# Leaving out the constant products of TensorE behind the branch, in an attention and FP4 feed-forward kernel on eight cores

**Profiler page.** The page is one execution under the profiler, slowest core; times in us unless marked ns, Lnnn a source line. Parts: engine busy times, 40 slices in busy tenths (PEclk is TensorE's granted clock), DMA queues, the critical chain, the costliest instruction groups (busy, mean ns, idle before and its releaser), DMA issues.

```text
span 133.4 us, 2790 instructions; the slowest of 8 cores (125.1 to 133.4 us)
## 1 busy us (share of the span) xinstructions
PE 115.5 (87%) x1040; PEld 72.5 (54%) x1040; DVE 93.0 (70%) x198; ACT 68.2 (51%) x139; POOL 59.4 (45%) x87
## 2 busy tenths in 40 slices
PE   5983799898891999994999999599999999799891
PEld 2541333344571766653686767257766556457670
DVE  4005889999837766795898878856578887776611
ACT  0594836588773534267495864255823563324120
POOL 3320398491340860069127335534365565457500
PEclk9999559999999655899999999869999999999999
DMA  3899984234297012260000000000000000100111
GB/s 57 229 230 247 376 270 103 70 74 137 73 283 296 0 29 70 63 227 1 5 0 0 5 1 2 5 0 0 5 0 0 0 0 7 31 2 0 31 36 36
DMA packets 5667, 10.01 MB, mean 75 GB/s; under 512 B 1024, under 2 KB 3852, under 8 KB 5652
## 3 DMA queue, kind: packets, MB, share of 16 engines
q1 hardware_dynamic: 5652, 9.80, 25.9%
HBM read 7.69 MB, written 0.41 MB: 61 GB/s over the span
## 4 chain that ended last, share of the span: by engine, by line
PE 55%; SPq 14%; DMA 13%; DVE 6%; issue 4%; ACT 3%; POOL 2%; POOLq 0%
PE psum L1044 16%; SPq L259 11%; PE psum L1078 8%; DMA key<-in_keys 8%; PE psum L1013 6%; DMA w_raw<-in_w_up 5%; PE psum L1096 5%; PE psum L1035 5%; PE psum L1119 4%; PE psum L986 3%; PE psum L1003 2%; PE psum L993 2%; DVE x_inv L733 2%; POOL f_shift L331 2%; PE psum L955 1%
## 5 line engine op out<-in xcount | busy, mean ns | idle before, releaser
L704 DVE TENSOR_REDUCE neg_max<-psum 100x1 f32<-100x361 f32 x64 | 31.9, 525 | 5.4 <-PE psum L1096 4.0
L518 ACT ACTIVATE probs<-psum 128x400 f32<-128x400 f32 (+1 forms) x48 | 22.0, 502 | 14.0 <-PE psum L1119 13.6
L955 PE MATMUL psum<-ones 128*128 128x361 f16 x87 | 25.9, 391 | 2.2 <-POOL minus_one L317 1.4
L1096 PE MATMUL psum<-key_stack,query_stack 96*100 96x361 f16 x64 | 23.6, 389 | 3.4 <-DVE neg_max L704 2.9
L1044 PE MATMUL psum<-wgu,x_t 128*100 128x352 f32 x64 | 22.9, 493 | 2.1 <-DVE w_raw L776 1.5
L1119 PE MATMUL psum<-query_stack,key_stack 97*128 97x200 f16 (+1 forms) x96 | 15.1, 261 | 2.3 <-ACT probs L518 1.9
L1096 PEld LDWEIGHTS psum<-key_stack,query_stack 96*100 96x100 f16 x64 | 8.4, 139 | 13.5 <-DVE neg_max L704 11.2
L1044 PEld LDWEIGHTS psum<-wgu,x_t 128*100 128x100 f32 x64 | 10.4, 176 | 8.9 <-issue 3.1
L955 PEld LDWEIGHTS psum<-ones 128*128 128x128 f16 x87 | 10.5, 123 | 7.1 <-issue 2.5
L1119 PEld LDWEIGHTS psum<-query_stack,key_stack 97*128 97x128 f16 (+1 forms) x96 | 8.4, 112 | 8.3 <-ACT probs L518 4.8
L370 POOL TENSOR_TENSOR w_raw<-w_g,w_scale 128x1536 f32<-128x1536 f32 (+1 forms) x3 | 8.2, 2735 | 8.8 <-DVE w_g L751 8.7
(11 more groups left out here) (91 smaller groups left out, 181.3 us busy)
## 6 DMA issues: line engine op xcount, KB each, us to landing
val_ones<-in_values SPq DMA_DIRECT2D x4, 408.0 KB, 8.4
key<-in_keys SPq DMA_DIRECT2D x2, 541.5 KB, 8.9
key_t<-in_keys_t SPq DMA_DIRECT2D x3, 361.0 KB, 10.4
key_stack<-k_hi SPq DMA_DIRECT2D x24, 45.1 KB, 2.0
w_raw<-in_w_gate SPq DMA_DIRECT2D x1, 768.0 KB, 12.0
w_raw<-in_w_up SPq DMA_DIRECT2D x1, 768.0 KB, 7.3
w_raw<-in_w_down SPq DMA_DIRECT2D x1, 704.0 KB, 4.1
mask_t<-in_mask SPq DMA_DIRECT2D x1, 541.5 KB
```

What stands on the lines that cost most here:

```text
L518: nc.scalar.activation(probs[(KT * b + kt) % PROBS][0:rows, j, :, :].rearrange("p g q -> p (g q)"), psum[0:rows, SCORE + n % SCORE_BANKS, ...
L704: nc.vector.tensor_reduce(neg_max[b % 2][:, h:h + 1], psum[0:S, MAXB + (H * b + h) % MAX_BANKS, 0:L], AX.X, ALU.max, negate=True).then_inc ...
L955: nc.tensor.matmul(psum[:, SPARE, 0:L], ones[:, 0:P], ones[:, 0:L], start=True, stop=True)
L1096: last = nc.tensor.matmul(dst, query_stack[0:SPLIT_ROWS, b % STACKS, a, c, :], key_stack[0:SPLIT_ROWS, b % STACKS, a, :], start=True, stop ...
```

**Timings so far.**

| what | before |
|---|---|
| time, median of 3 runs | 133.92 us (133.82 to 134.12) |
| the profiled execution, its own time | 135.25 us |
| its span on the slowest core (core 1) | 133.4 us |
| spans of the eight cores | 125.1 to 133.4 us |
| mean granted clock of TensorE, core 1 / highest of the cores | 0.922 / 0.973 |
| TensorE busy, core 1 | 115.5 us (87%), 1040 products |
| VectorE / ScalarE / GpSimd busy | 93.0 / 68.2 / 59.4 us |
| constant products (line 955) | 87, 25.9 us busy, 391 ns mean |

**Computes.**

```python
q = layernorm(x)
scores = einsum('bhqd,bhkd->bhqk', heads(q), heads(ctx)) + mask
weights = softmax(scores, axis=-1)
x = x + relu(merge(einsum('bhqk,bhkd->bhqd', weights, heads(ctx))) @ wo_w.T + wo_b)
f = layernorm(x)
# fp4_linear rounds both operands to FP4 with a scale per block of 16
h = silu(fp4_linear(f, w_gate)) * fp4_linear(f, w_up)
return x + fp4_linear(h, w_down)
```

**Change tried.** The 51 constant products that stand in `attend_and_feed`, behind the branch, are left out. The 36 ahead of the branch (20, 5, 6 and 5) stay. Nothing else is moved. The core of the diff:

```diff
                     last.then_inc(s["scores_ready"], 1)
 
-                fill(1)
                 for h in range(0, 2):
                     max_scores(0, h)
-                fill(2)
                 max_scores(0, 2)
-                fill(1)
                 max_scores(0, 3)
...
                 max_scores(0, 9)
-                fill(8)
                 max_scores(0, 10)
-                fill(1)
                 max_scores(0, 11)
...
                 max_scores(0, 15)
-                fill(4)
                 turn_max(0, after=("queries", 2))
-                fill(1)
                 for h in range(0, 2):
                     max_scores(1, h)
...
                 scores(1, 7)
-                fill(2)
                 scores(1, 8)
-                fill(1)
                 scores(1, 9)
...
                 max_scores(3, 3)
-                fill(1)
                 max_scores(3, 4)
```

**Effect.** Change in run time: +3.1%.

The time went from 134.02 us (median of 4 runs, 133.82 to 139.12) to 138.18 us (median of 4 runs, 137.81 to 138.62): 1.0308 of before, with an interval of 1.0245 to 1.0371. The kernel is slower by 3.1%. The profiled execution took 137.81 us, with a span of 136.0 us on its slowest core, now core 4.

What follows compares the result with a forecast made beforehand. The prediction took loads to bound the slowest core until 40.9 us and TensorE from 43 to 56 us. It summed 133.9 - 1.8 (products) + 3 (early clock) + 1.5 (later drop) = 136.6 us, range 131.5 to 141.5.

Steps and rivals of the forecast that it cites:

- the clock would be lost between 14 and 40 us: Without constant products TensorE follows VectorE with gaps, so the clock, 0.50 from 14 to 20 us, was expected back later.
- this would make the slowest core about 3 us late at 43 us: 30 to 40 us at the lower level: 6 us more, partly absorbed by 2.68 us idle, so about 3 us late.
- its strongest rival: TensorE late, without the 2.68 us gap, at upper level by 43 us; end near 131.5 us; chance of faster 0.32.
- leaving out the six products from 43 to 56 us returns 1.8 us: From 43 to 56 us TensorE is the bound; six constant products on the chain, about 0.30 us each, return 1.8 us.
- products ahead of 43 us cost nothing: Slowest core: waits run through the loads until 40.9 us, TensorE idle 2.68 us before 43.16, so these products cost nothing.
- a longer pause near 60 us might bring a second fall: The longer gap before 61.88 us may bring another clock drop, priced at half a chance of 3 us, 1.5.
- the products behind 56 us: Constant products behind 56 us stand beside idle time, such as 1.70 us before 61.88, so leaving them out returns little.
- The sum: Whole kernel: 133.9 - 1.8 + 3 + 1.5 = 136.6 us; chance of slower by over 0.2%: 0.60.

**Why the prediction was right in direction and wrong in two of its terms.**

The main cause of the measured slowdown: TensorE pauses for 2.0 us, between 53 and 60 us by the core, while the layer norm of the first element is made. Behind that pause its clock falls to the lower level and, without two constant products behind it (one directly, one some 4 us later), stays there for 14 to 17 us on some cores, although TensorE is busy throughout. The ruler is the product that transposes the maxima, once per element, called the first to the fourth turn: from the third turn to the fourth it is 18.2 us on the slowest core before, and 24.0 to 24.9 us on the four slowest cores after. With only those two of the 51 products back, the kernel took 133.7 us against 134.9 for the kernel before on that chip (ratio 0.9905, 0.9837 to 0.9974); with all 51 out, 138.2 against 134.0 (ratio 1.0308).

Point by point:

- **That the clock would be lost between 14 and 40 us: right.** It was at 0.50 on every core, from 13 to 16 us until 36 to 43 us; before, this first low stretch ended at 18 to 21 us.
- **That this would make the slowest core about 3 us late at 43 us: wrong.** It was priced on the work of TensorE alone. On the four cores that were earliest before, the second turn stood at 41.5 to 42.3 us; after, it is at 42.9 to 45.5 us on all eight. On the slowest core it is earlier, 46.4 before and 45.5 after: before, four cores paused for 1.3 to 2.7 us ahead of 43 us, the slowest of them for the loads of the up weights; after, no core waits for more than 0.3 us at a time from 30 to 47 us. What the prediction named as its strongest rival (TensorE late, so no pause, so no fall of the clock from 43 us on) came true on seven of eight cores until 54 us. On the slowest core a low stretch of 6.8 us remained, from 47 to 54 us, in place of 10.2, and the third turn came 1.4 us earlier than before (58.0 against 59.5).
- **That leaving out the six products from 43 to 56 us returns 1.8 us: not measured apart.** It is part of those 1.4 us, with the clock.
- **That products ahead of 43 us cost nothing: not borne out, near the noise.** With the 34 early ones out and the 17 late ones kept, the kernel took 132.7 us against 134.3 (ratio 0.9859, 0.9726 to 0.9992).
- **That a longer pause near 60 us might bring a second fall, for 1.5 us, half a chance of 3: the fall came, its size was too small by far, and its reason was another.** It measured 5.8 us on the slowest core (23.95 against 18.16 us from the third turn to the fourth), and four of eight cores had it. As the slowest core sets the time, half a chance per core is nearly a certainty for the kernel: in each of its executions two or more cores ended at a mean clock of 0.835 or lower. And where TensorE is the bound, the lower level takes nearly twice the time (1.47 against 0.81 us for the 32 products of one attention group). The pause did grow, from 1.70 to 2.01 us, but its length does not decide: with five products kept ahead of it, it was 1.70 us again and the long low stretch came (13.7 us on four cores); with two kept behind it, it was 2.01 us and no low stretch behind it was over 6.8 us. The prediction took the products behind 56 us to be worth little, as they stand beside idle time; two of them held nearly the whole loss off.
- **The sum.** For the slowest cores of the two profiled executions: 1.4 us earlier at the third turn, 5.8 more to the fourth, and 1.8 less from there to the end (54.0 against 55.8 us, as another low stretch, from 85 to 89 us before, is absent): +2.6 us, as the spans show (136.0 against 133.4). That this is so near the forecast of +2.7 us is luck: +3 stood for a core that came out earlier, and +1.5 for a fall that cost 5.8. The medians of the unprofiled runs moved by more, 4.2 us: the profiled execution of the kernel before took 135.25 us, 1.2 more than its median.

Two rivals were ruled out by runs. The early low stretch, from 14 to 40 us, does not carry the loss: with the 34 early products back and the late ones out the kernel took 140.3 us against 134.3 (ratio 1.0395), and with the 34 out and the 17 late ones in, 132.7 (ratio 0.9859, 0.9726 to 0.9992), below the time of before. Nor does the number or place of the instructions: with all 51 in place but 16 columns each, 138.3 us against 134.3. And what counts is the recovery, not the approach: with only the five products ahead of the pause the kernel took 138.8 us against 134.9, so they won nothing, and the two behind it nearly everything (133.7 us; all seven, 132.7 against 134.3).

The Trainium skill, page "TensorE: Matmul & The Clock Gate", Part 1, says that "the default state is throttled, and activity releases the throttle". The runs agree as far as that the clock falls behind the pause of 2.0 us and is back sooner with two constant products behind it (near 64 us in place of 74). But TensorE can read as busy and stay at the lower level: on core 4, with all 51 out, it was busy 12.00 us of the 12 from 62 to 74 us at a clock of 0.50.

What stays open: why the kernel's own products behind the pause leave the clock low on some cores (0, 3, 4, 5 in the profiled execution) and bring it back after 3 to 7 us on others (1, 2, 6), and why on core 7 it does not fall there. Open, too, is how the early products cost time. With them in and the late ones out, six of eight cores had a low clock between 43 and 56 us; on three of these a wait of 1.5 to 2.8 us stands ahead of it, on the other three none over 0.7 us, and no run took that wait away by itself. And with only the two products behind the pause, one core in each of four of the ten runs was 132.9 to 134.1 us long at a clock near 0.845, which no trace explains.

**What to carry to other kernels.**

In this kernel constant products were worth their time only where TensorE is the bound directly after: two of 51, behind a pause, were worth more than all the others together, and the 34 in the stretch where TensorE follows VectorE and the loads won nothing and rather cost time (ratio 0.9859 without them, 0.9726 to 0.9992). So read the granted clock per stretch and per core, find the pause after which it stays low while TensorE is busy, and try the products behind it before those ahead of it. On eight cores price such a fall by the worst core, not by the average.

**What the runs showed of the hardware that was not expected.**

A profile row can read busy for 12 us on end and still be at half the clock (core 4, 62 to 74 us, 6.00 of 6 us busy twice, 0.50). And a lower clock early can make the end earlier: with the clock low from about 15 to 38 us on all cores and the late products kept, the kernel took 132.7 us against 134.3, while TensorE waited for no longer than 0.4 us at a time from 30 to 47 us, against pauses of up to 2.7 us before. That the missing pauses are the reason is argued, not shown.
